# A gated recurrence and six attention layers on one core: the loops written out, P.V in another slot

### What does this kernel compute?

```python
xn = layernorm(x)
# recurrence branch
u  = gelu(xn @ W_u.T + b_u) * sigmoid(xn @ W_g.T + b_g)
s_t = s_{t-1} @ A.T + u_t @ Bm.T ;  y_t = s_t @ Cm.T + D
# transformer branch, DEPTH = 6, 16 heads of 64, window 32
h = xn
for i in range(6):
    q, k, v = split(shift_tokens(h) @ Wqkv[i])          # 128 -> 3 * 1024
    q, k = l2norm(q) * qs[i], l2norm(k) * ks[i]
    q, k = rotary(q), rotary(k)                         # with xpos scales
    sim  = 8 * q @ k.T      # each window of 32 queries against its own and the previous window
    o    = softmax(masked sim) @ v
    h    = o @ Wo[i] + h
    m    = layernorm(shift_tokens(h)) * g + b
    a, gate = split(m @ W1[i] + b1)
    h    = a * gelu(gate) @ W2[i] + b2 + h
out = x + y * silu(h)
```

### Which lines change?

Every loop is written out, so each engine has one straight program. P.V moves from lag 15 to lag 16, that is, from the slots of the scores into those of the transposed P and the v projection; the Newton iteration goes from lag 4 to 5, and Wo and the feed-forward lags move by zero to two slots. The order within a slot changes on all engines; the scan uses three banks instead of four.

```diff
-L_SS, L_NEWTON, L_SCALE, L_TR = 2, 4, 6, 7
+L_SS, L_NEWTON, L_SCALE, L_TR = 2, 5, 6, 7
 L_V = 6
-L_S, L_EXP, L_NORM, L_PT, L_PV = 11, 12, 13, 14, 15
-F_WO, F_MID, F_MEAN, F_CENT, F_SQ, F_VAR, F_VCOPY, F_DIAG = 19, 23, 25, 26, 26, 26, 27, 28
-F_BC, F_XN, F_AFF, F_W1, F_GEL, F_HID, F_W2, F_END = 28, 29, 31, 32, 32, 33, 34, 35
+L_S, L_EXP, L_NORM, L_PT, L_PV = 11, 12, 13, 14, 16
+F_WO, F_MID, F_MEAN, F_CENT, F_SQ, F_VAR, F_VCOPY, F_DIAG = 20, 25, 26, 27, 27, 27, 28, 27
+F_BC, F_XN, F_AFF, F_W1, F_GEL, F_HID, F_W2, F_END = 28, 30, 31, 33, 33, 34, 35, 36
...
 def all_steps(eng, step):
-    for s in range(LEAD):
-        step(s, s % 2, s % B)
-    with eng.Fori(0, DEPTH - 1) as l:
-        for i in range(LEAD, LEAD + B):
-            step(B * l + i, i % 2, i % B)
-    with eng.Fori(((DEPTH - 1) * B + LEAD) // 2, STEPS // 2) as j:
-        step(2 * j, 0, None)
-        step(2 * j + 1, 1, None)
-    for s in range(STEPS, STEPS + LEAD):
-        step(s, s % 2, None)
+    for s in range(STEPS + LEAD):
+        step(s, s % 2, s % B if s < STEPS else None)
...
-            return banks[2 + i % 4][:, 0:nb * count].rearrange("p (b n) -> p b n", b=nb)
+            return banks[3 + i % 3][:, 0:nb * count].rearrange("p (b n) -> p b n", b=nb)
```

The waits that change with it on TensorE:

```diff
                     a, k, st, pr = quad(s, par, v, L_S)
                     if live(a, QUADS):
                         if k % 2 == 0:
                             wait(pe, tr_evac, st * SLOTS + 4 * (k // 2 + 1))
+                        wait(pe, pt_evac, pt_units(s, v))
                         wait(pe, v_evac, v_units(s, v - 1, L_V))
...
                     a, k, st, pr = quad(s, par, v, L_PT)
                     if live(a, QUADS):
                         wait(pe, p_norm, a + 1)
                         wait(pe, sub_done, upto(a + 2, QUADS))
+                        wait(pe, pt_evac, a)
```

More of the change, by code:

```diff
@@ L61, in live @@
 def live(unit, count):
-    return 0 <= unit < count if isinstance(unit, int) else True
+    return 0 <= unit < count
 def unit(s, par, v, lag):
@@ L96, in pv_units, with pt_units @@
     return upto(s * QPS + (v - L_PV) // 2 + 1, QUADS)
+def pt_units(s, v):
+    return upto(s * QPS + (v - L_PT) // 2 + 1, QUADS)
 def s_units(s, v):
@@ L104, in upto @@
 def upto(count, most):
-    return min(count, most) if isinstance(count, int) else count
+    return min(count, most)
 def wait(eng, sem, count):
-    if not isinstance(count, int) or count > 0:
+    if count > 0:
         eng.wait_ge(sem, count)
 def in_fill(s, v, end):
-    return 2 * (s * SLOTS + v) + end if isinstance(s, int) else 10 ** 6
+    return 2 * (s * SLOTS + v) + end
 def scan_pieces():
@@ L335, in load_layer @@
                         sp.dma_start(wq_sb[:, col:col + 512],
-                                     wqkv[bass.ds(l, 1)].rearrange("o p n -> (o p) n")[:, col:col + 512])\
+                                     wqkv[l, :, col:col + 512])\
                           .then_inc(in_qk[c], 16)
@@ L346, in load_layer @@
                     wait(sp, tab_done, l * 2)
-                    sp.dma_start(scales[:, :, :], qk_scales[bass.ds(l, 1)].rearrange("o p c d -> (o p) c d"))\
+                    sp.dma_start(scales[:, :, :], qk_scales[l])\
                       .then_inc(in_scl, 16)
@@ L351, in load_layer @@
                     wait(sp, wo_ready, l * B)
-                    sp.dma_start(wo_sb[:, :, :], wo[bass.ds(l, 1)].rearrange("o p h n -> (o p) h n")).then_inc(in_wo, 16)
+                    sp.dma_start(wo_sb[:, :, :], wo[l]).then_inc(in_wo, 16)
                 if slot == F_END + 1:
                     wait(sp, ff_final, l * B)
-                    sp.dma_start(w1_sb[:, :], w1[bass.ds(l, 1)].rearrange("o p n -> (o p) n")).then_inc(in_ffn, 16)
-                    sp.dma_start(w2_sb[:, :, :], w2[bass.ds(l, 1)].rearrange("o p c n -> (o p) c n"))\
+                    sp.dma_start(w1_sb[:, :], w1[l]).then_inc(in_ffn, 16)
+                    sp.dma_start(w2_sb[:, :, :], w2[l])\
                       .then_inc(in_ffn, 16)
-                    sp.dma_start(prm[:, :], params[bass.ds(l, 1)].rearrange("o p n -> (o p) n")).then_inc(in_ffn, 16)
+                    sp.dma_start(prm[:, :], params[l]).then_inc(in_ffn, 16)
             def step(s, par, b_):
                 for v in range(SLOTS):
-                    if b_ is not None and not isinstance(s, int):
+                    if LEAD <= s < LEAD + (DEPTH - 1) * B:
                         load_layer(s, v, b_)
-                    if isinstance(s, int) and s * SLOTS + v == Y_SLOT:
+                    if s * SLOTS + v == Y_SLOT:
                         sp.wait_ge(yT_done, 4)
@@ L376, in step @@
                             wait(sp, o_ready, (st - 1) * QPS)
-                            wait(sp, zeroed, st + 1 if isinstance(st, int) and st < 2 else 2)
+                            wait(sp, zeroed, min(st + 1, 2))
                         wait(sp, v_evac, v_units(st, vv, 0))
@@ L460, in step @@
                     g = s * SLOTS + v
-                    recurrence(in_fill(s, v, 0))
                     if live(g, UNITS):
@@ L471, in step @@
                         project(QK_ps, par, tile, QK_COLS[2 * half + kind]).then_inc(qk_ready, 1)
+                    recurrence(in_fill(s, v, 0))
                     u, vv, st, pr = unit(s, par, v, L_TR)
@@ L479, in step @@
                         mm.then_inc(tr_ready, 1)
[L483 to L490, removed]
+                    u, vv, st, pr = unit(s, par, v, L_V)
+                    if live(u, UNITS) and vv % 2 == 0:
+                        c = vv // 2
+                        if vv < 4 and pr == 0:
+                            wait(pe, in_v[c], 16 * (st // B + 1))
+                        wait(pe, v_evac, v_units(st, vv, 0) - 1)
+                        wait(pe, sub_done, s_units(s, v))
+                        project(V_ps, pr, c // 2, V_COLS[c % 2]).then_inc(v_ready, 1)
                     a, k, st, pr = quad(s, par, v, L_S)
@@ L508, in step @@
                         mm.then_inc(s_ready, 1)
+                    a, k, st, pr = quad(s, par, v, L_PT)
+                    if live(a, QUADS):
+                        wait(pe, p_norm, a + 1)
+                        wait(pe, sub_done, upto(a + 2, QUADS))
+                        wait(pe, pt_evac, a)
+                        for ct in range(4):
+                            mm = pe.transpose(PT_ps[:, P * ct:P * (ct + 1)], E[:, k, P * ct:P * (ct + 1)], ident)
+                        mm.then_inc(pt_ready, 1)
+                    for k in range(QPS):
+                        f, pr = batch(s, par, v, F_WO + k)
+                        if f is not None:
+                            if k == 0:
+                                if pr == 0:
+                                    wait(pe, in_wo, (f // B + 1) * 16)
+                                wait(pe, var_copied, f)
+                            wait(pe, o_evac, f * QPS + k + 1)
+                            for h in (2 * k, 2 * k + 1):
+                                mm = pe.matmul(BANK_WO[:, 0:N], wo_sb[:, h, :], OT[:, pr, h, :],
+                                               start=(h == 0), stop=(h == HP - 1))
+                            if k == QPS - 1:
+                                mm.then_inc(wo_ready, 1)
                     a, k, st, pr = quad(s, par, v, L_PV)
                     if live(a, QUADS):
+                        if k == 0:
+                            for c in range(4):
+                                wait(pe, v_moved[c], moved(st + 1, c))
+                        wait(pe, pt_evac, a + 1)
+                        wait(pe, o_evac, a)
+                        wait(pe, nw_seq, newtons_begun(s, v))
                         for w in range(NW_TOK):
@@ L520, in step @@
                         mm.then_inc(o_ready, 1)
[L522 to L547, removed]
                     f, pr = batch(s, par, v, F_W2)
@@ L568, in step @@
                                   start=True, stop=True).then_inc(bc_ready, 1)
[L570 to L582, removed]
                     f, pr = batch(s, par, v, F_W1)
@@ L593, in step @@
                         ff_w1(f, pr, [2])
+                    recurrence(in_fill(s, v, 1))
+                    f, pr = batch(s, par, v, F_MEAN)
+                    if f is not None:
+                        wait(pe, xs_done, 2 * (f + 1))
+                        wait(pe, hid_done, (f - 1) * NCH + 2)
+                        pe.matmul(BANK_MEAN[:, 0:N], mean_w[:, :], xs[:, :], start=True, stop=True)\
+                          .then_inc(mean_ready, 1)
             def ff_w1(f, par, chunks):
@@ L637, in stage @@
                 b = s % B
-                src = xT[:, b, :] if isinstance(s, int) else xT[:, bass.ds(b, 1), :].rearrange("p o n -> p (o n)")
+                src = xT[:, b, :]
                 act.copy(x_sh[0:64, par, :], src[0:64, :]).then_inc(x_staged, 1)
@@ L648, in step @@
                     g = s * SLOTS + v
[L649 to L654, removed]
                     if live(g, UNITS):
```

(50 more changed lines are left out.)

### What does the profiler show before the change?

One profiled execution on the slowest core, in us unless ns is written; L12 is line 12 of the kernel. 1 busy time (PEld: TensorE's weight loads), 2 busy tenths in 40 slices (PEclk: granted clock), 3 DMA queues, 4 the chain that ended last, 5 costly groups with the idle time before them and its releaser, 6 DMA issues.

```text
span 1795.4 us, 76262 instructions
## 1 busy us (share of the span) xinstructions
PE 1681.7 (94%) x30558; PEld 1220.6 (68%) x30558; DVE 1396.3 (78%) x2607; ACT 1127.2 (63%) x2083; POOL 1130.7 (63%) x1066
## 2 busy tenths in 40 slices
PE   5789999999999999989999999999999999999986
PEld 2356777777767777767777776777776777767764
DVE  4677888888878888877888787888877888878753
ACT  2255666666656676656667666666765676667653
POOL 0367677666666676666667676676666666666641
PEclk9699999999999999999999999999999999999999
DMA  3132223322222332322323222323322232322222
GB/s 103 24 85 62 60 58 73 87 71 69 63 55 61 91 77 58 73 60 58 81 70 78 66 63 53 89 68 72 75 56 57 70 88 71 74 57 60 56 58 71
DMA packets 82901, 122.12 MB, mean 68 GB/s; under 512 B 25168, under 2 KB 28752, under 8 KB 82256
## 3 DMA queue, kind: packets, MB, share of 16 engines
q1 hardware_dynamic: 82512, 116.84, 27.1%
HBM read 20.28 MB, written 2.10 MB: 12 GB/s over the span
## 4 chain that ended last, share of the span: by engine, by line
PE 90%; issue 5%; DVE 3%; ACT 1%; DMA 0%; POOL 0%; SPq 0%; DVEq 0%; POOLq 0%; ACTq 0%
PE QKb L455 19%; PE O L516 12%; PE F L579 10%; PE S L455 9%; PE VTb L478 9%; PE S L504 8%; PE S L527 5%; PE F L602 4%; PE F L603 3%; PE F L552 3%; PE S L497 2%; PE F L546 2%; PE F L567 1%; PE F L559 1%; DVE t L845 1%
## 5 line engine op out<-in xcount | busy, mean ns | idle before, releaser
L982 POOL TENSOR_TENSOR t<-t 128x512 f32<-128x512 f32 x384 | 488.4, 1272 | 426.5 <-DVE t L845 421.9
L845 DVE TENSOR_TENSOR t<-QKb,table 128x1024 f32<-128x1024 f32 x384 | 469.1, 1222 | 176.2 <-ACT sq L658 174.1
L455 PE MATMUL QKb<-wq_sb,x_sh 128*128 128x512 f32 x768 | 412.7, 620 | 20.6 <-issue 15.4
L658 ACT ACTIVATE sq<-QKb 128x512 f32<-128x512 f32 x384 | 229.5, 598 | 303.3 <-PE QKb L455 253.2
L968 POOL TENSOR_TENSOR t<-t,rn 128x512 f32<-128x512 f32 x384 | 401.0, 1044 | 5.8 <-issue 5.8
L478 PEld LDWEIGHTS VTb<-cst,t 128*128 128x128 f32 x1536 | 193.6, 142 | 204.1 <-issue 202.0
L959 POOL TENSOR_TENSOR E<-E,rs 128x512 f32<-128x512 f32 x192 | 200.7, 1045 | 177.1 <-DVE rs L894 177.1
L706 ACT COPY OT<-O 128x512 f32<-128x512 f32 x192 | 112.6, 586 | 264.8 <-PE O L516 263.8
L516 PE MATMUL O<-PT,V 64*64 64x32 f32 x12288 | 230.8, 221 | 44.6 <-issue 44.0
L516 PEld LDWEIGHTS O<-PT,V 64*64 64x64 f32 x12288 | 203.9, 135 | 63.2 <-issue 45.6
L835 DVE TENSOR_REDUCE ss<-sq 128x16 f32<-128x1024 f32 x192 | 231.9, 1208 | 10.7 <-issue 10.7
(11 more groups left out here) (137 smaller groups left out, 2223.0 us busy)
## 6 DMA issues: line engine op xcount, KB each, us to landing
V<-v_tok SPq DMA_DIRECT2D x1440, 64.0 KB, 2.3
wq_sb<-in_wqkv SPq DMA_DIRECT2D x36, 256.0 KB, 2.9
wo_sb<-in_wo SPq DMA_DIRECT2D x6, 512.0 KB
w_sb<-in_w SPq DMA_DIRECT2D x6, 341.0 KB, 3.0
w_sb<-in_w SPq DMA_DIRECT2D x6, 192.0 KB, 2.9
y_spill<-OT SPq DMA_DIRECT2D x1, 1024.0 KB, 4.3
V<-y_spill SPq DMA_DIRECT2D x1, 1024.0 KB, 8.1
out<-V SPq DMA_DIRECT2D x4, 256.0 KB, 2.9
```

The lines of the kernel that those rows point to most:

```text
L455: return pe.matmul(out_, x_sh[:, pr, P * tile:P * (tile + 1)], wq_sb[:, col:col + 512], start=True, stop=True)
L658: act.activation(sq[:, v % 4, :], QK_ps, ACT.Square).then_inc(sq_done, 1)
L845: dve.tensor_tensor(t12[:, v, :, :].rearrange("p c (h d) -> p c h d", h=8), QK_ps.rearrange("p (h d) -> p h d", h=8).unsqueeze(1) .to_broa ...
L982: pool.tensor_tensor(w, w, t12[:, v, 1, :].rearrange("p (h c d) -> p h c d", h=8, c=2)[:, :, ::-1, :], ALU.add).then_inc(add_done, 1)
```

### How fast was the old version?

| what | before |
|---|---|
| median time of 3 runs | 1793.89 us |
| profiled execution: time / span | 1797.21 us / 1795.4 us |
| TensorE matmul (PE) busy | 1681.7 us, 94%, 30558 instructions |
| VectorE (DVE) busy | 1396.3 us, 78% |
| ScalarE (ACT) busy | 1127.2 us, 63% |
| GpSimd (POOL) busy | 1130.7 us, 63% |
| chain that ended last | PE 90%, issue 5%, DVE 3%, ACT 1% |
| PE idle before `O` (L516), put down to issue | 44.0 us in 49 places, longest 1.5 us |
| PE idle before `QKb` (L455), put down to issue | 15.4 us in 4 places, longest 4.2 us |
| PE idle before `QKb` (L455), waiting for DVE | 5.2 us in 8 places |
| DMA queue of instructions (q8) | 4.18 MB in 255 packets |

### What happened to the run time?

Change in run time: -2.5%.

The changed kernel took 1748.3 us (1745.76 to 1748.49, 4 runs) against 1791.35 us (1787.98 to 1799.83, 4 runs): a ratio of 0.975, 95% interval 0.9722 to 0.9777, about 43 us less. The profiled execution's span fell from 1795.4 to 1746.7 us, by 48.7 us; sums over the trace are of this execution.

What follows compares the result with a forecast made beforehand. TensorE's matmul stream was taken to bound the steps from about 150 us to the drain. 1794 - 27 (loops) - 35 (issue before P.V) + 4 (drain) = 1736 us, between 1712 and 1774; faster by over 1% with 0.85.

Steps and rivals of the forecast that it cites:

- The loops' new iterations cost 27 us, gone with the loops.: TensorE at four new loop iterations: 15.4 us held plus four times about 3 us at reduced clock, 27 us saved.
- Of 44 us before P.V I count on 35.: TensorE's 44.0 us of issue before P.V: large matmuls between scores and P.V, a slot later, should save 35 us.
- The arithmetic stays, so the change can only take gaps out or put waits in.: TensorE's matmul stream, about 150 us to the drain: same work, so only gaps removed or waits added change the time.
- 4 us more in the drain.: End of the kernel: P.V, Wo and the feed-forward part end one slot later, about 4 us more.
- The way to the other side: Next q/k projection's waits for its bank reach 0.2 us in each of 384 slots: 77 us more, 1813 us; slower 0.05.

### Why was the prediction right in its total, and where its steps missed?

Main cause: TensorE was held up because P.V's 64 small matmuls stood directly behind the scores' 64, and instructions came too slowly for them. In the new order, with P.V in the next slot, its idle time for issue before P.V fell from 44.0 us to 0, also when the loops were kept. With only the loops written out and the old order kept, it stayed at 47.9 us and the kernel at 1788.0 us (ratio to before 0.9987, interval 0.9968 to 1.0007). With 128 matmuls of P.V in a row in the new order it was 21.0 us again. In the kernel with only the loops written out the gaps lay whole multiples of 125 matmuls apart, which with their weight loads and a few others are 256 instructions.

- "The loops' new iterations cost 27 us, gone with the loops." The size is that of the trace before (15.4 us of idle time, and 12 us lost to half clock behind it); in the new order, putting the loops back cost 20 to 25 us at their new iterations. But the step took the gain as independent of the rest. In the old order it was worth 1 us, which is within the noise: gaps in P.V grew to 47.9 us, and 6.8 us went to half clock behind four of them. The new order with the loops kept was worth 5 us (1787.7 against 1793.0 us), in a kernel whose longer steps, mostly for earlier waits ahead of P.V, cost it 18 us; both changes together gave 43.
- "Of 44 us before P.V I count on 35." The mechanism was right in the main, the size too small. All 44.0 us went. (Large matmuls in between are not enough by themselves: with the Wo matmuls put between the scores and P.V in two of four slots of the old order, 36.3 us of idle time stayed.) The 43 middle steps had 76 us above their undisturbed pace of 33.27 us, in which loops, P.V gaps and clock are together; none is left.
- "The arithmetic stays, so the change can only take gaps out or put waits in." This is the step that failed. The order itself has a price: a border between whole-array and small-tile matmuls costs about 0.1 us, Wo taking 0.86 us between large blocks, 0.96 next to a small one, 1.06 between two. With the Wo matmuls put in the midst of the scores, which makes two borders more in 96 slots, both prices came again. P.V and the scores are now separate blocks, with two borders more per quad (the scores and the product of four heads). The pace went from 33.27 to 34.17 us a step, 39 us over 43 steps, of which 0.76 x 43 = 33 are borders and 6 lie in the scores' blocks. This ate half of the 76 us.
- "4 us more in the drain." From the start of the last step to the end it took 111.6 us instead of 112.3; no loss.
- The way to the other side, that TensorE would wait 77 us for VectorE to free the projection's bank, did not happen: 10.6 us instead of 5.2, none of it behind 142 us.
- Not in the sum: the first four steps were 11 us shorter. There were 4.6 us of idle time for issue there, in P.V gaps of 1.5, 1.5 and 1.4 us and one of 0.3 beside them. TensorE also ran at half clock for 20.5 us there instead of 37.6 us, which is up to 8.6 us less loss, 3.4 of it behind those gaps. What of the new order kept the clock up among the recurrence was not tested.

So 1736 us was forecast and 1748.3 measured because a gain put too low (62 us instead of 76 in the middle, and 11 at the start) met a loss of 39 us that the sum did not have. That the total came within 12 us of the forecast is in part luck: 25 us too little and 39 us too much stood against each other.

### What carries over to other kernels?

A gap on a saturated TensorE that is put down to issue and wanders through a run of small matmuls is a matter of how fast instructions are used: count them between gaps, and lay longer matmuls between the runs; writing the loops out did not take these gaps away here. Weigh against it that every run of small tiles that stands alone costs two borders; here the split and the straight program together gave 76 us in the middle steps, and the split cost 39. Two savings of the same resource must not be added without a run of each alone: here the loops alone gave 1 us, the new order with loops 5 us, and both 43.

### What did the runs show of the hardware that was not expected?

- Writing loops out did not measurably speed up the old order (ratio 0.9968 to 1.0007), though each new iteration had held TensorE 3.7 to 4.2 us: the gaps elsewhere grew instead, from 44.0 to 47.9 us in all and from at most 1.54 to 1.86 us. Why they grow stays open. In every straight kernel they lay 125 or 126 matmuls, or a multiple of that, apart; the kernels whose quickest 250 matmuls took 8.5 to 9.2 us had them, and those at 10.1 us or more had none.
- The length of one gap does not settle what the clock does. In the old order without loops, stretches of 5 us behind gaps of 1.41, 1.63, 1.66 and 1.86 us had a mean granted clock of 0.71, 0.76, 0.70 and 0.66, and behind a gap of 1.75 us it stayed at 1.00. In the kernel before, a P.V gap of 1.54 us left it at 1.00, and one of 1.38 us brought 0.66.
- A change between two kinds of small tiles, 64*32 and 64*64, showed no price, while each change between small tiles and the whole array cost 0.1 us.
- The border cost appears in the start-to-start times only. In the page TensorE's busy time rises from 1681.7 to 1695.2 us, which looks like better use and is partly loss.
